# Sinkhorn attention: peaks as the exponentials' bias, row sums from their accumulator, products split around the row peaks

**Profiler page.** The page is one execution under the profiler, slowest core; times in us unless marked ns, Lnnn a source line. Parts: engine busy times, 40 slices in busy tenths (PEclk is TensorE's granted clock), DMA queues, the critical chain, the costliest instruction groups (busy, mean ns, idle before and its releaser), DMA issues. The chain is left out here.

```text
span 4026.8 us, 141272 instructions
## 1 busy us (share of the span) xinstructions
PE 3567.4 (89%) x52145; PEld 2331.4 (58%) x52145; DVE 2538.8 (63%) x4871; ACT 2640.9 (66%) x5079; POOL 2180.0 (54%) x3042
## 2 busy tenths in 40 slices
PE   5888988898888888988899898699999998599999
PEld 3555555555555555555555554577777777344443
DVE  5877777777777777777777775445555554422222
ACT  2788878887888788878888887233333333266665
POOL 3666666666666666666666663135444444333333
PEclk8999999999999999999999999699999999699999
DMA  3322232232223222322222221000000000133232
GB/s 102 88 84 85 86 86 83 83 87 83 83 83 88 81 83 84 88 83 84 84 86 86 84 84 38 1 3 3 3 3 3 3 3 3 28 77 73 68 73 63
DMA packets 247586, 250.68 MB, mean 62 GB/s; under 512 B 42320, under 2 KB 242384, under 8 KB 242896
## 3 DMA queue, kind: packets, MB, share of 16 engines
q1 hardware_dynamic: 247120, 244.29, 21.9%
HBM read 138.81 MB, written 105.38 MB: 61 GB/s over the span
## 5 line engine op out<-in xcount | busy, mean ns | idle before, releaser
L404 DVE TENSOR_REDUCE mx<-scores 128x8 bf16<-128x1024 f32 x768 | 937.9, 1221 | 522.3 <-PE scores L698 514.3
L574 ACT ACTIVATE prob<-scores 128x512 f32<-128x512 f32 x768 | 457.8, 596 | 231.4 <-PE scores L716 219.4
L577 ACT ACTIVATE prob<-biased 128x512 f32<-128x512 f32 x768 | 485.0, 632 | 188.2 <-DVE biased L414 186.7
L528 POOL TENSOR_TENSOR rstd<-var,minus_half 128x4 f32<-128x4 f32 x384 | 394.7, 1028 | 291.5 <-DVE var L481 291.3
L414 DVE TENSOR_TENSOR biased<-scores,bias 128x512 f32<-128x512 f32 x768 | 522.1, 680 | 0.0
L733 PE MATMUL attended<-prob,v 128*32 128x128 f32 x12288 | 497.1, 280 | 14.3 <-issue 13.2
L710 PE MATMUL scores<-neg_ident,mx 128*128 128x128 bf16 x6144 | 478.6, 221 | 1.4 <-DVE mx L404 1.4
L698 PE MATMUL scores<-right,left 32*128 32x128 f16 x6144 | 305.5, 217 | 190.8 <-ACT prob L574 138.2
L716 PE MATMUL scores<-bias,ident 128*128 128x512 f16 x1536 | 459.9, 381 | 0.0
L1654 ACT ACTIVATE m_hid<-m_bank,m_b 128x512 f32<-128x512 f32 x512 | 324.0, 683 | 204.3 <-PE m_bank L1615 204.3
L698 PEld LDWEIGHTS scores<-right,left 32*128 32x128 f16 x6144 | 179.5, 93 | 383.6 <-ACT prob L574 176.6
(11 more groups left out here) (270 smaller groups left out, 6936.7 us busy)
## 6 DMA issues: line engine op xcount, KB each, us to landing
q_image<-qt SPq DMA_DIRECT2D x768, 128.0 KB
left<-q_image SPq DMA_DIRECT2D x384, 128.0 KB, 2.1
right<-q_image SPq DMA_DIRECT2D x384, 128.0 KB, 2.2
m_gate_rows<-gates_dram SPq DMA_DIRECT2D x64, 512.0 KB, 6.2
out<-x_sb SPq DMA_DIRECT2D x8, 512.0 KB, 3.8
moe_w_sb<-moe_w SPq DMA_DIRECT2D x1, 1024.0 KB, 6.5
hid<-mlp SPq DMA_DIRECT2D x1, 768.0 KB, 4.8
bias<-c_bias SPq DMA_DIRECT2D x2, 256.0 KB, 3.2
```

Source lines behind the costliest of these rows:

```text
L404: e.tensor_reduce(mx[:, 2 * (pair % 2):2 * (pair % 2) + 2, :], pairs_ps[:, pair % 2].rearrange("p h (b t) -> p h b t", t=S), AX.X, ALU.max ...
L528: e.tensor_tensor(rstd[:], var[:], c.minus_half[:, 0:GB], ALU.pow).then_inc(rooted, 1)
L574: e.activation(prob[:, 2 * pair + 1, :], score_ps[(2 * pair + 1) % SBANKS][:], ACT.Exp, scale=SCALE).then_inc(s.exped, 1)
L577: e.activation(prob[:, 2 * pair, :], biased[:, pair % 2, :], ACT.Exp, scale=SCALE).then_inc(s.exped, 1)
```

**Old kernel.**

| what | value |
|---|---|
| time, median of 3 runs | 4025.57 us (4022.84 to 4029.56) |
| profiled execution: its own time | 4028.65 us |
| profiled execution: span | 4026.8 us |
| busy, whole span | TensorE 89%, ScalarE 66%, VectorE 63%, GpSimd 54% |
| 2590 to 3440 us (Sinkhorn): busy us | TensorE 770.97, VectorE 442.74, ScalarE 312.23, GpSimd 378.97; granted clock 1.00 |
| ScalarE copy of the sums, 128x128 (L1145) | x176, first at 2591.9 us, last at 3433.6 us, 277 ns each |
| ScalarE exponential, 128x512 (L1136) | 593 ns each; two per unit |

**Computes.**

```python
def _sinkhorn(log_scores, tau):
    la = log_scores / tau
    for _ in range(5):
        la = la - jax.nn.logsumexp(la, axis=-1, keepdims=True)
        la = la - jax.nn.logsumexp(la, axis=-2, keepdims=True)
    la = la - 0.5 * (logsumexp(la, axis=-1, keepdims=True) + logsumexp(la, axis=-2, keepdims=True))
    return jnp.exp(la)

# x: 128 batches of 128 positions, 64 features; 4 heads of 16
mixed = (1.0 - g) * scores + g * quantum      # two bilinear forms of x per head
attn = _sinkhorn(mixed, tau)                  # 512 matrices of 128 x 128
out = jnp.einsum('bhij,bhjd->bhid', attn, v)
```

**Modification.** The peak reductions are negated. The peak that varies along the partitions is no longer subtracted by a matmul of 256 columns; it enters as the bias of the exponential, which therefore runs on one matrix at a time (8 instructions of 128 columns per unit instead of 2 of 512). The peak that varies along the free axis is still added by matmuls, now with a positive identity. The exponentials of the ij orientation also write their sum over the free axis into `row_sums`, and VectorE takes the reciprocal of that in slot 0; the product, copy and transpose of slot 0 are gone. Each product is issued in two halves with the row-peak shift between them, the column-peak shift comes ahead of the transpose in the same slot, and VectorE takes the column peaks ahead of the slot's reciprocal. The exponentials of a unit move to the slot of its shifts, behind the copy of the sums.

```diff
         valb = sb("valb", [P, SB, AH, QROWS])
         rmax, cmax = (sb(n, [P, 2, 2, 2], BF16) for n in ("rmax", "cmax"))
 
+        row_sums = sb("row_sums", [P, AH, SB])
+
+        one_ident = c.neg_ident
+
         half_xt = lambda n: c.xt[:, n * (SPAIRS * S):(n + 1) * (SPAIRS * S)].rearrange(
             "p (h b t) -> p h b t", h=AH, b=SB)
         k_ij = (sb("k_ij", [P, AH, SB, S])[:], half_xt(0))
...
         UNITS = 2 * AH
 
         per_set = {"zset": 1, "ut_ps": 4, "ut": 4, "val_ps": 1, "val": 1, "scored": 2 * UNITS, "rmaxed": UNITS,
-                   "rowed": UNITS, "cmaxed": UNITS, "coled": UNITS, "exped": UNITS, "summed": SLOTS, "rows": SLOTS,
-                   "turned": SLOTS, "factor": SLOTS - 1, "pool": 6, "valb": 1, "out_ps": 1, "out_t": 2, "back": 2,
+                   "rowed": UNITS, "cmaxed": UNITS, "coled": UNITS, "exped": UNITS, "summed": SLOTS - 1, "rows": SLOTS - 1,
+                   "turned": SLOTS - 1, "factor": SLOTS - 1, "pool": 6, "valb": 1, "out_ps": 1, "out_t": 2, "back": 2,
                    "att": 2, "att_ps": 1, "att_t": 1, "proj": 1, "res": 1, "x": 1, "fin": 1}
         for n in names[names.index("peaked"):]:
             per_set[n] = 1
...
                     ins.then_inc(s.mixed, 1)
                     e.wait_ge(s.mixed, n[0])
 
+                e.tensor_copy(one_ident[:], c.ident[:])
                 e.wait_ge(c.late_loaded, 16 * LATE_LOADS)
                 two_pi = float(2 * np.pi)
 
...
                         if n == 0:
 
                             e.wait_ge(s.out_ps, G(k - 1))
-                        for ji, t in enumerate((k_ij, k_ji)):
-                            ins = e.activation(t[parity][:, h, 4 * half:4 * half + 4, :].rearrange(
-                                "p (i m) t -> p m i t", m=2), both_rows(n, ji), ACT.Exp)
+
+                            e.wait_ge(s.factor, G(k - 1) * (SLOTS - 1) + 1)
+
+                        for ji, (t, peaks) in enumerate(((k_ij, rmax), (k_ji, cmax))):
+                            for i in range(2):
+                                for m in range(2):
+                                    ins = e.activation(t[parity][:, h, 4 * half + 2 * i + m, :],
+                                                       pair_rows(n, m, ji)[:, i * S:(i + 1) * S], ACT.Exp,
+                                                       bias=peaks[:, n % 2, m, i:i + 1],
+                                                       accum_out=row_sums[:, h, 4 * half + 2 * i + m:4 * half + 2 * i + m + 1] if ji == 0 else None)
                         ins.then_inc(s.exped, 1)
 
                 def step(k, par):
                     for t in range(SLOTS):
-                        exp(k + 1, 1 - par, t - 3)
-                        if live(k):
-                            e.wait_ge(s.summed, G(k) * SLOTS + t + 1)
+                        if live(k) and t > 0:
+                            e.wait_ge(s.summed, G(k) * (SLOTS - 1) + t)
                             e.activation(rows[:], bank[6][:, 0:S], ACT.Copy).then_inc(s.rows, 1)
+                        exp(k + 1, 1 - par, t - 2)
                         if t == 0 and live(k - 3):
 
                             e.wait_ge(s.shifted, G(k - 2))
...
                 def largest(k, n, ready, ji, out, done):
                     if live(k) and 0 <= n < UNITS:
                         e.wait_ge(ready, (G(k) * UNITS + n + 1) * (2 if ready is s.scored else 1))
-                        e.tensor_reduce(out[:, n % 2], both_rows(n, ji), AX.X, ALU.max).then_inc(done, 1)
+
+                        e.tensor_reduce(out[:, n % 2], both_rows(n, ji), AX.X, ALU.max, negate=True).then_inc(done, 1)
 
                 def average(t, k, source):
                     if live(k):
...
                     sums = bank[7][:, 0:P].rearrange("p (h r) -> p h r", h=AH)[:, :, 0:SB]
                     for t in range(SLOTS):
                         largest(k + 1, t - 2, s.scored, 0, rmax, s.rmaxed)
-                        if live(k):
-                            e.wait_ge(s.turned, G(k) * SLOTS + t + 1)
+                        largest(k + 1, t - 2, s.rowed, 1, cmax, s.cmaxed)
+                        if t == 0 and live(k):
+                            e.wait_ge(s.exped, G(k + 1) * UNITS)
+                            e.reciprocal(diag(ub), row_sums[:]).then_inc(s.factor, 1)
+                        if t > 0 and live(k):
+                            e.wait_ge(s.turned, G(k) * (SLOTS - 1) + t)
                             if t == SLOTS - 3:
 
                                 e.wait_ge(s.pool, G(k) * 6)
...
                                 e.tensor_copy(kv[:], sums).then_inc(s.fin, 1)
                             if t < SLOTS - 1:
                                 e.reciprocal(diag((ub, vb)[t % 2]), sums).then_inc(s.factor, 1)
-                        largest(k + 1, t - 2, s.rowed, 1, cmax, s.cmaxed)
                         if t == 1 and live(k + 2):
                             average("f", k + 2, x_of(k + 2))
                         if t == 2:
...
                     if live(k) and 0 <= n < UNITS:
                         e.wait_ge(ready, G(k) * UNITS + n + 1)
                         for m in range(2):
-                            e.matmul(pair_rows(n, m, along), c.neg_ident[:], bcast(peaks[:, n % 2, m], S),
-                                     start=False, stop=False, skip_group_check=True)
-                        for m in range(2):
                             for i in range(2):
                                 mm = e.matmul(pair_rows(n, m, 1 - along)[:, i * S:(i + 1) * S],
                                               peaks[:, n % 2, m, i:i + 1].broadcast_to([P, S]),
-                                              c.neg_ident[:], start=False, stop=True, skip_group_check=True)
+                                              one_ident[:], start=False, stop=True, skip_group_check=True)
                         mm.then_inc(done, 1)
+
+                def product(par, t, batches):
+                    kern = (k_ji, k_ij)[t % 2][par]
+                    for b in batches:
+                        for h in range(AH):
+                            mm = e.matmul(bank[6][QROWS * h:QROWS * (h + 1), 0:S], (vb, ub)[t % 2][:, h, b, :],
+                                          kern[:, h, b, :], start=b == 0, stop=b == SB - 1,
+                                          skip_group_check=True)
+                    return mm
 
                 def step(k, par):
                     for t in range(SLOTS):
-                        shift(k + 1, t - 3, cmax, s.cmaxed, 1, s.coled)
-                        if live(k):
-
-                            if t > 0:
-                                e.wait_ge(s.factor, G(k) * (SLOTS - 1) + t)
-                            else:
-                                e.wait_ge(s.exped, G(k + 1) * UNITS)
-                            e.wait_ge(s.rows, G(k) * SLOTS + t)
-                            kern = (k_ji, k_ij)[t % 2][par]
-                            for b in range(SB):
-                                for h in range(AH):
-                                    lhs = c.diag_ones[:, b, :] if t == 0 else (vb, ub)[t % 2][:, h, b, :]
-                                    mm = e.matmul(bank[6][QROWS * h:QROWS * (h + 1), 0:S], lhs, kern[:, h, b, :],
-                                                  start=b == 0, stop=b == SB - 1, skip_group_check=True)
-                            mm.then_inc(s.summed, 1)
+                        if live(k) and t > 0:
+                            e.wait_ge(s.factor, G(k) * (SLOTS - 1) + t)
+                            if t > 1:
+                                e.wait_ge(s.rows, G(k) * (SLOTS - 1) + t - 1)
+                            product(par, t, range(0, SB // 2))
+
                         shift(k + 1, t - 2, rmax, s.rmaxed, 0, s.rowed)
+                        if live(k) and t > 0:
+                            product(par, t, range(SB // 2, SB)).then_inc(s.summed, 1)
                         if t == 0 and live(k + 1):
                             e.wait_ge(s.zset, G(k + 2))
 
...
                                 mm = e.matmul(bank[4][:, q * P:(q + 1) * P], zset[:, q * S:(q + 1) * S],
                                               wv[:].rearrange("p a d -> p (a d)"), start=True, stop=True)
                             mm.then_inc(s.val_ps, 1)
-                        if live(k):
-                            e.wait_ge(s.rows, G(k) * SLOTS + t + 1)
-
-                            if t > 0:
+                        shift(k + 1, t - 2, cmax, s.cmaxed, 1, s.coled)
+                        if live(k) and t > 0:
+                            e.wait_ge(s.rows, G(k) * (SLOTS - 1) + t)
+
+                            if t > 1:
                                 e.wait_ge(s.factor, G(k) * (SLOTS - 1) + t)
                             else:
                                 e.wait_ge(s.fin, G(k))
```

**Predicted.** TensorE was taken to end most Sinkhorn waits, with VectorE's loop the bound in most slots after the change. Per set 3.5 us gained less 4.3 lost, 0.8 us longer, about 5 us in all: 4030 us, range 3990 to 4065.

**After the run.** The edit cost 1.8% of the run time.

| | changed kernel | kernel before |
|---|---|---|
| time, median of 4 runs | 4095.3 us (4092.59 to 4111.13) | 4024.2 us (4022.48 to 4029.56) |
| ratio | 1.0183, 95% interval 1.0155 to 1.021 | |
| profiled execution: its own time, span | 4111.13 us, 4109.3 us | 4028.65 us, 4026.8 us |
| first to last copy of the sums (Sinkhorn) | 2600.6 to 3516.0 us | 2591.9 to 3433.6 us |

The change costs 71 us. The profiled execution of the changed kernel is its longest, 16 us over the median; its mean granted clock is 0.955, that of the other three 0.960 to 0.962. The first copy of the changed kernel is that of slot 1; the kernel before had copied slot 1 at 2596.4 us. So the tower in front of the Sinkhorn stage is within some 4 us of what it was, and from the last copy to the end it is 593 us in both; the stage itself is longer.

A forecast was written before the change was run, and what follows sets the result against it.

The forecast's parts named there:

- The first slot's product goes: Slot 0 of each set: of 5.0 us between two products some 2.5 us of other matmuls stay, so 2.5 us go.
- the column shift and its wait: Last slot of a set: both go, about 1.0 us gained, part of 3.5 us per set.
- The row peaks are wanted 1 us earlier: Sinkhorn slots: wanted after half a product, costing 0.1 to 0.4 us in five or six of eight slots, some 2.3 us.
- the missing 256-column matmuls: Four matmuls removed per unit, worth their issue distance: about 0.23 us per pair and 0.46 us per unit.
- the loop through VectorE: Sinkhorn slots: grows by the half product, about 0.4 us, and becomes the bound in five or six of eight slots.
- TensorE's own round: TensorE's time per round in the Sinkhorn stage, beside the side matmuls: shrinks from 4.2 to 3.7 us.
- ScalarE's eight small exponentials: ScalarE: eight of 128 columns, estimated 1.8 us pipelined, more if the accumulator costs, replace two of 593 ns.
- hold up one square: Eighth slot: the square queues behind the exponentials, delaying sum, routing and next row peak by 1 to 3 us, taken as 2.

**Why the prediction was wrong.**

The forecast was 4030 us, 6 us over the kernel before; the changed kernel takes 4095.3 us, 71 us over it (ratio 1.0183). The main cause is the new order of the work, and in it two places. The larger is the row-peak shift put between the halves of the product: on a kernel that has only the bias and accumulator part, this alone took the time from 3985 to 4091 us, and TensorE's wait for the row peaks from 0.41 to 1.09 us per unit. The second is the square of a side layer norm, which the exponentials now hold up, and the fall of TensorE's clock behind it: in the changed kernel, moving that one instruction ahead of the exponentials took the time from 4095 to 4032 us.

In order, by medians, starting from 4024 to 4027 us before: bias, accumulator and no product in slot 0 bring it to 3985 us; both peaks ahead of the reciprocal to 3949 us; halves, column shift and exponentials in their new places, but the square first, to 4032 us; the square behind the exponentials to 4095 us. In the 83 us of the third change the halves were not taken back alone, but the same five slots of the set grew in it, by about as much, as with the halves alone.

The steps of the forecast, per full set; the figures come from the distances of the copies of the sums in the profiled executions:

- *The first slot's product goes, 2.5 us, and in the last slot the column shift and its wait, 1.0 us: together 3.5 us.* Right. With the square first, so that the clock is near full, the last slot's sums and the next set's slot 1 stand 5.13 us apart, against 7.60 us with slot 0 between them, and slot 9 to 10 takes 3.65 us against 4.95 us: together 3.8 us.
- *The row peaks are wanted 1 us earlier, which costs 0.1 to 0.4 us in five or six of eight slots, some 2.3 us, net of what the missing 256-column matmuls save.* This step failed in size, and 2.3 us was already the upper end of its own terms. With the square first, the eight steps from slot 1 to slot 9 took 4.4 us more than before: six of them grew, by 0.5 to 1.5 us each, and two shrank, by 0.3 and 0.6 us. TensorE waited 0.90 us per unit for the row peaks, against 0.26 us before. I set the loop through VectorE against TensorE's own round and took the difference. But before the change the row peaks had a whole product, 1.96 us, to come in, and in four of the eight slots they already came up to 1 us behind its end, because VectorE did side work first; with half of the product (0.98 us) taken away, these four waits grew by 0.6 to 0.9 us. Two such slots of the changed kernel waited 1.83 and 1.48 us.
- *ScalarE's eight small exponentials take some 1.8 us and hold up one square, 1 to 3 us, taken as 2.* The wait is as described, somewhat larger: the eight take 2.4 us where the two large ones took 1.1 us, TensorE stood 3.55 us, and with the clock kept up by filler the square still cost 2.6 us (58.0 against 55.4 us). The accumulator's part is small: its matrices follow one another in 0.35 us, the others in 0.26 us. The Trainium skill, page "ScalarE: Activation LUTs", section "Step-by-step: what each stage is for", gives 0.833 ns per element whatever the function; by that, as an estimate, both forms stream for 0.85 us. Against the rows, that leaves some 1.5 us for eight instructions and 0.2 us for two.
- *Nothing was said of TensorE's clock: the step was missing.* It was 1.00 before. In the set shown it fell to 0.50, the 1.2 GHz level, while TensorE stood those 3.55 us, and stayed there for some 13 us; over the full sets the mean was 0.91. Filling that stand with matmuls that serve nothing brought the mean to 0.99 and the time from 4095 to 4065 us. The Trainium skill, page "TensorE: Matmul & The Clock Gate", section "The HAM clock gate", has the gate at half or full rate and at nothing between. By that, the trace agrees: the 4 us stretches show 0.50 and 1.00, and values between only where it changed.

The forecast's sum was 3.5 us gained and 4.3 us lost, 0.8 us more per set. Measured were 3.8 us gained and 10.4 us lost: 4.4 us by the late row peaks, 2.6 us by the held square, 3.4 us by the clock (61.4 to 58.0 us with the filler), 6.6 us more per set. So of the 5.8 us that the forecast was short of, the clock is 3.4 us, the row peaks 2.1 us and the square 0.6 us, less the 0.3 us that more was gained. The split is approximate: its terms were measured in different kernels, and the profiled execution of the changed kernel ran 16 us over its median, at a lower clock. By medians the clock is worth 30 us in the whole kernel, less than 3.4 us per set, and the square 33 us. The forecast's 4030 us lies near the 4032 us of the kernel with the square first; that is luck, as late row peaks that cost more stand there against a square that costs nothing.

Both losses hang on the new order: put on the kernel before, with its large exponentials, the order alone cost 129 us, and there too slot 8 to 9 was long (8.38 against 5.27 us).

**What to carry to other kernels.**

An instruction sequence that hides a wait is slack, and cutting it in two gives half of it away: before moving a wait forward, read when its releaser comes, slot by slot, not how long the loops are. When a change has a part that removes work and a part that reorders, try each alone; here the first gave 42 us, one of the reorders (both peaks ahead of the reciprocal) a further 36 us, and the halves took 106 us. And a stand can cost again behind itself, through the granted clock: here it was 3.55 us in a set, and the half clock behind such stands was worth some 30 us of the whole time.

**What was not expected of the hardware.**

- The granted clock fell during a stand of 3.55 us of TensorE and came back about 13 us later. With the square ahead of the exponentials the longest stand was 2.18 us; the clock still fell in six sets between 2700 and 3330 us, for a shorter while, and was 0.98 on average. With whole products and both peaks first, where one stand there was above 1.4 us (1.79 us), it was 1.00.
- Matmuls added in the stand, which serve nothing, made the changed kernel 30 us faster.
- An exponential with an accumulator output shows as two records, 366 ns and a read of 203 ns, but they overlap: the next exponential starts 0.35 us after the one before.
